# One register load a visit in place of two, in the edge stage of a graph attention layer with a mixture of experts

## The chip, the core and the metric

The kernel runs on one core of one Trainium2 chip. The metric is the device time of one execution in microseconds, smaller is better. TensorE multiplies matrices, VectorE (DVE in the profile) and ScalarE (ACT) work on tiles, GpSimd (POOL) issues the indirect transfers, SyncE (SP) issues the plain ones. Each engine has a sequencer that runs its own stream of instructions in order, register instructions among them; the engines meet through semaphores.

## The reference

There are 6250 nodes with 256 features and 206,250 edges, sorted by their destination. The graph layer is, cut to what matters:

```
z   = einsum('ni,hid->nhd', layernorm(x), W)          # 4 heads of 64
e   = leaky_relu(es[src] + ed[dst])                    # es, ed: z against two vectors
ex  = exp(e - segment_max(e, dst)[dst])
msg = (ex / segment_sum(ex, dst)[dst])[:, :, None] * z[src]
x   = x + segment_sum(msg, dst)
```

Behind it x goes through a second normalisation, a gate that picks 2 of 16 experts for each node, the two experts' feed-forward layers, another normalisation and a residual sum.

## The kernel before

The program has stages one behind the other: a projection (z and the two scores of each node go into a table in HBM), the edge stage, the gate and the sorting of nodes by expert, the experts, and the combination. The change lies in the edge stage, but for one operation in the projection.

In the edge stage the edges stand in chunks of 128, and a **group** is four chunks, 512 edges; there are 403 groups. The nodes stand in 49 tiles of 128. Since the edges are sorted by destination, a group touches one tile or a few that follow one another. A **visit** is a pair of a group and a tile that it touches; there are 451 visits, and most groups have one. Which group and tile a visit has depends on the data, so the projection stage works out tables of one word a visit in one partition: `visit_tile`, `visit_group`, and `visit_word`, which holds at place v the ring place of the group of visit v (its number modulo 8) plus 8 times the tile of visit v - 2.

- GpSimd (line 615) gathers, for each group, four times 128 rows of the table (1040 bytes each) into one of 8 places of `ring`. Before it, `gather` waits until the message of the last visit to the group that had the place is made (line 611, semaphore `b_msg`).
- SyncE loads the destination numbers of pairs of groups, spread over the partitions, into `dst_bc` (line 569), and counts on in `b_group` and `b_rows` as gathers and rows land.
- VectorE's loop goes over the visits with one stage function after the other, each at its own lag: `look_up` (line 735, lag 7) loads `visit_word` into a register; `e_add` (680, lag 6), `e_lrelu`, `e_shift`, `e_clamp` make the argument of the exponential from 128x16 numbers; `make_ST` (line 666, lag 0) makes the transposed one-hot of the destinations, 128x512, from `dst_bc`; `accumulate` (754, lag 9) adds a finished sum to `acc`; `one_hot` (672, lag 7) makes the other one-hot; `message` (740, lag 7) multiplies the gathered rows by the weights. The order of the stages in the loop body is written by hand, and one round of the loop holds 8 visits.
- TensorE runs `destination` (line 822, eight matmul instructions a visit: the scores of the destinations through the transposed one-hot) and `weigh` (line 833, eight a visit: the weighted sum of messages for a tile).
- ScalarE copies scores out of the ring (783), places the destinations relative to the tile (773) and takes the exponentials (790, 792), with two register loads of its own a visit.

`make_ST` and the users of the looked-up word, before:

```
group = dve.value_load(visit_group[0:1, bass.ds(v, 1)], ...)         # make_ST
slot = group & (RING - 1)
dve.wait_ge(b_rows, k * PAIRS + (group >> 1) + 1)
...
word[0] = dve.value_load(visit_word[0:1, bass.ds(v, 1)], ...)        # look_up
slot = word[0] & (RING - 1)                                          # message
tile = (word[0] >> (RING.bit_length() - 1)).with_bounds(...)         # accumulate
```

Of the kernel before, what the change touches and what calls it, by code (L numbers as in the profile page):

```python
# [30 lines left out]
ALU = mybir.AluOpType  # L31
# [5 lines left out]
RING = 8  # L37
# [11 lines left out]
PAD_DST = 1 << 20  # L49
AHEAD = 6  # L50
ZR = 12


def pipeline(eng, count, unroll, head, stages, tail=0, rounds=None):
# [33 lines left out]
def early(item, depth):  # L88

    return isinstance(item, int) and item < depth  # L90


def gnn_moe_kernel(nc, E, x, x_turned, src_cols, dst_cols, dst_flat, dst_last, W, a_src, a_dst, gate_w, gate_b, w1, b1, w2, b2, gamma, beta, out):
# [4 lines left out]
    NT = -(-N // P)  # L98
# [4 lines left out]
    CHUNKS = -(-E // P)  # L103
    GROUPS = -(-CHUNKS // G)
    assert GROUPS * G * P > E
    FULL = E // (G * P)
    VISITS = FULL + NT
    BLOCKS = -(-CHUNKS // P)
# [27 lines left out]
    with whole:  # L136
# [24 lines left out]
        visit_group = sb(graph, "visit_group", [1, VISITS], I32)  # L161
        visit_word = sb(graph, "visit_word", [1, VISITS], I32)
# [45 lines left out]
        a_mod = sem("a_mod"); a_mod_saved = sem("a_mod_saved")  # L208
        a_z = sem("a_z"); a_store = [sem(f"a_store{i}") for i in range(ZR)]
        with ExitStack() as ctx:  # L210
# [18 lines left out]
            npass_f = sb(ctx, "npass_f", [P, 2])  # L229
            z_out = sb(ctx, "z_out", [P, ZR, D + 2 * HEADS])  # L230
            psA = [ps(ctx, f"psA{i}") for i in range(3)]
# [128 lines left out]
            def _(dve):  # L360
                step = stepper(dve, a_vstep)
# [70 lines left out]
                def aside(t, s, r):  # L432

                    if not isinstance(t, int):
                        return
                    if t == EARLY + 3:
                        dve.wait_ge(a_es, EARLY)
                        find_spread(0, 0, EARLY)
                    if t == TABLES:

                        dve.wait_ge(a_last, 16)
                        nc.vector.tensor_copy(last_f[:, :], last_i[:, :]).then_inc(a_last_f, 1)
                        step(nc.vector.tensor_scalar(thr[:, 0:1], iota_p[:, :], float(P), float(P), ALU.mult, ALU.add))
                    if t == TABLES + 3:
                        dve.wait_ge(a_last_ps, 1)
                        step(nc.vector.tensor_scalar(below[:, 2, 0:FULL], psA[0][:, 0:FULL], thr[:, 0:1], None, ALU.is_lt))
                        step(nc.vector.tensor_reduce(thr[:, 1:2], below[:, 2, 0:FULL], AX.X, ALU.add))
                        step(nc.vector.scalar_tensor_tensor(out=thr[:, 2:3], in0=iota_p[:, :], scalar=1.0, in1=thr[:, 1:2], op0=ALU.add, op1=ALU.add))
                        nc.vector.tensor_scalar(below[:, 0, 0:VISITS], iota_f[:, 0:VISITS], thr[:, 2:3], None, ALU.is_ge).then_inc(a_ge, 1)
                        nc.vector.tensor_scalar(below[:, 1, 0:GROUPS], iota_f[:, 0:GROUPS], thr[:, 1:2], None, ALU.is_gt).then_inc(a_ge, 1)  # L450
                    if t == TABLES + 6:
                        dve.wait_ge(a_cnt, 2)
                        step(nc.vector.tensor_scalar(visit_base[:, :], psA[1][:, 0:VISITS], -float(P), None, ALU.mult))
                        step(nc.vector.tensor_copy(visit_tile[:, :], psA[1][0:1, 0:VISITS]))
                        step(nc.vector.scalar_tensor_tensor(out=visit_group[:, :], in0=psA[1][0:1, 0:VISITS], scalar=-1.0,
                                                            in1=iota_f[0:1, 0:VISITS], op0=ALU.mult, op1=ALU.add))
                        step(nc.vector.tensor_scalar(visit_slot[:, :], visit_group[:, :], RING - 1, None, ALU.bitwise_and))
                        step(nc.vector.tensor_copy(visit_word[:, :], visit_slot[:, :]))
                        step(nc.vector.scalar_tensor_tensor(out=visit_word[:, MSG_TO_ACC:VISITS], in0=visit_tile[:, 0:VISITS - MSG_TO_ACC],
                                                            scalar=float(RING), in1=visit_slot[:, MSG_TO_ACC:VISITS], op0=ALU.mult, op1=ALU.add))  # L460
                        step(nc.vector.memset(group_free[:, 0:RING], 0))
                        step(nc.vector.tensor_tensor(group_free[:, RING - 1:GROUPS + 1], psA[2][0:1, 0:GROUPS - RING + 2],
                                                     iota_f[0:1, 0:GROUPS - RING + 2], ALU.add))
                    if t == EARLY + 5:
                        dve.wait_ge(a_edges[0], 16)
                        step(nc.vector.tensor_scalar(dst_mod[:, :], dst_raw[:, :], P - 1, None, ALU.bitwise_and))
                        nc.vector.tensor_copy(dst_mod_h[:, :], dst_mod[:, :]).then_inc(a_mod, 1)
# [65 lines left out]
        with ExitStack() as ctx:  # L533
# [87 lines left out]
            def _(dve):  # L621
                step = stepper(dve, b_vstep)
# [5 lines left out]
                with dve.Fori(0, npass) as k:  # L628
# [5 lines left out]
                    def pass_step(instruction):  # L634
# [8 lines left out]
                                                             in1=pass_tmp[:, :, :], op0=ALU.mult, op1=ALU.max))  # L643
                    pass_step(nc.vector.scalar_tensor_tensor(out=nodes[:, :, HEADS:SH], in0=decided[:, :, :], scalar=FAR,
                                                             in1=pass_tmp[:, :, :], op0=ALU.mult, op1=ALU.add))
# [12 lines left out]
                    base = k * VISITS  # L658

                    def make_ST(v, s, r):  # L660
                        group = dve.value_load(visit_group[0:1, bass.ds(v, 1)], min_val=0, max_val=GROUPS - 1)
                        slot = group & (RING - 1)
                        dve.wait_ge(b_rows, k * PAIRS + (group >> 1) + 1)
                        if not early(v, SR):
                            dve.wait_ge(b_dest, base + v - SR + 1)
                        nc.vector.tensor_scalar(ST[:, s, :], dst_bc[:, bass.ds(slot, 1), :].rearrange("p o f -> p (o f)"), iota_p[:, 0:1], None, ALU.is_equal).then_inc(b_ST, 1)  # L666
# [65 lines left out]
                    word = [None]  # L732

                    def look_up(v, s, r):
                        word[0] = dve.value_load(visit_word[0:1, bass.ds(v, 1)], min_val=0, max_val=RING * NT - 1)

                    def message(v, s, r):
                        slot = word[0] & (RING - 1)
# [6 lines left out]
                    def accumulate(v, s, r):  # L745
                        if isinstance(v, int) and v + MSG_TO_ACC >= VISITS:
                            tile = dve.value_load(visit_tile[0:1, bass.ds(v, 1)], min_val=0, max_val=NT - 1)
                        else:
                            tile = (word[0] >> (RING.bit_length() - 1)).with_bounds(min_val=0, max_val=NT - 1)
                        dve.wait_ge(b_sum, base + v + 1)  # L750
                        if not early(v, 1):
                            dve.wait_ge(b_acc, base + v)
                        at = acc[:, bass.ds(tile, 1), :].rearrange("p o c -> p (o c)")
                        nc.vector.tensor_tensor(at, at, psM[s % 2][:, 0:ROW], ALU.add).then_inc(b_acc, 1)  # L754
# [745 lines left out]
```

## Time and profile before

| | us |
|---|---|
| median of three runs | 3703.1 |
| lowest and highest of them | 3687.6, 3711.0 |
| profiled execution, its own time | 3701.1 |
| its span, first to last instruction | 3699.4 |
| edge stage in it | 95.8 to 2997.0 |

The profile is of one execution. Times are microseconds, mean durations in groups nanoseconds. An engine's idle time ahead of an instruction is given with what ended it; "issue" means that nothing that the profile shows was waited for, and "remote" that the last semaphore update cannot be put down to an instruction. Instructions of the sequencer (an engine's name with a q) don't count as busy time.

### The profile page before, as it was taken

The page shows a single profiled execution, that of the slowest core. Times are in us where ns is not written, and L with a number is a line of the kernel's source. Part 1 is how long each engine was busy: PE and PEld are TensorE (multiplying, and loading weights), DVE is VectorE, ACT ScalarE, POOL GpSimd, SP SyncE. Part 2 cuts the span into 40 slices and gives each one's busy share as a digit, 9 for nine tenths or more (in the row PEclk, how much of TensorE's full clock was granted, in tenths as well). Part 3 has the DMA queues.
Part 4 walks back from the last instruction along what each step waited for, and adds up shares of the span by engine and source line. Part 5 has one row for each costly group of instructions (what it writes and reads, how often), then busy time and mean ns, then how long its engine had stood idle before and what let it go on. Part 6 is the DMA issues. An engine that isn't in the chain of part 4 may idle for free. (4 is left out here: it accounts for less than half of the span.)

```text
span 3699.4 us, 63825 instructions
## 1 busy us (share of the span) xinstructions
PE 2426.8 (66%) x10829; PEld 2053.8 (56%) x10830; DVE 1716.8 (46%) x4828; ACT 753.0 (20%) x2857; POOL 1853.5 (50%) x1949
## 2 busy tenths in 40 slices
PE   5466676666665665656565655565665666799996
PEld 4455565555554554545454554454554546599993
DVE  6344444444444444544444444444444467633335
ACT  4011111111111111111111111111111152355556
POOL 1655555555545555555555555555555520555545
PEclk9676667767777777677767677777767765799999
DMA  7333333333333333333333333333333321463336
GB/s 268 102 92 91 94 88 93 92 89 93 95 86 92 92 92 95 88 93 90 92 91 91 91 94 89 92 92 92 94 90 92 92 84 64 136 197 103 102 101 211
DMA packets 183311, 380.62 MB, mean 103 GB/s; under 512 B 38837, under 2 KB 86880, under 8 KB 182474
## 3 DMA queue, kind: packets, MB, share of 16 engines
q0 software_dynamic: 87744, 243.02, 24.1%
q1 hardware_dynamic: 79656, 122.51, 10.5%
q10 hardware_dynamic: 15842, 14.43, 1.6%
q14 instruction: 57, 0.47, 0.0%
q8 instruction: 12, 0.20, 0.0%
HBM read 345.87 MB, written 33.93 MB: 103 GB/s over the span
## 5 line engine op out<-in xcount | busy, mean ns | idle before, releaser
L615 POOL DMA_INDIRECT ring<-z_table,src_idx x1612 | 1559.7, 968 | 1365.8 <-DVE msg L740 954.8
L833 PE MATMUL psMb<-msg,xs 128*128 128x260 f32 x3608 | 1294.0, 520 | 251.0 <-DVE msg L740 231.9
L822 PEld LDWEIGHTS psEb<-nodes,xs 128*128 128x128 f32 x3608 | 656.8, 261 | 992.1 <-issue 951.1
L822 PE MATMUL psEb<-nodes,xs 128*128 x3608 | 614.6, 298 | 891.1 <-DVE xs L666 660.4
L833 PEld LDWEIGHTS psMb<-msg,xs 128*128 128x128 f32 x3608 | 892.0, 260 | 440.1 <-issue 250.3
L666 DVE TENSOR_SCALAR xs<-dst_bc,iota_p 128x512 f32 x451 | 229.0, 508 | 1073.2 <-issue 729.8
L740 DVE TENSOR_TENSOR msg<-ring,psPb 128x1024 f32<-128x1024 f32 x451 | 548.5, 1216 | 41.1 <-issue 38.8
L790 ACT ACTIVATE msg<-earg 128x16 f32<-128x16 f32 x451 | 97.2, 216 | 1387.5 <-DVE earg L698 1252.3
L672 DVE TENSOR_TENSOR xs<-iota_f,psPb 128x512 f32<-128x512 f32 x451 | 307.2, 681 | 2.1 <-issue 2.1
L773 ACT ACTIVATE psPb<-dst_col,visit_base 128x4 f32 x451 | 120.4, 267 | 651.4 <-issue 645.8
L680 DVE TENSOR_TENSOR earg<-es_edge,psEb 128x16 f32<-128x16 f32 x451 | 75.8, 168 | 342.3 <-issue 329.1
L754 DVE TENSOR_TENSOR acc<-acc,psMb 128x260 f32 x451 | 189.7, 421 | 84.2 <-DMA acc<-in_x_turned_dram 67.5
L1272 PE MATMUL psHd<-xT,w_sb 128*128 128x128 f32 x1728 | 213.8, 278 | 0.0
L1284 PE MATMUL psYd<-w_all,hid 128*128 x864 | 205.9, 382 | 4.5 <-ACT hid L1307 2.4
L1272 PEld LDWEIGHTS psHd<-xT,w_sb 128*128 128x128 f32 x1728 | 204.9, 195 | 0.1
L783 ACT COPY es_edge<-ring 128x16 f32 x451 | 91.8, 204 | 523.2 <-issue 511.9
L1240 POOL DMA_INDIRECT rows_sb<-norm_rows,src_sb x108 | 109.7, 1016 | 175.1 <-DVE src_sb L1317 155.9
L1328 DVE COPY xT<-psXd 128x256 f32<-128x256 f32 x108 | 45.8, 425 | 266.0 <-PE psXd L1262 247.0
L1284 PEld LDWEIGHTS psYd<-w_all,hid 128*128 128x128 f32 x864 | 156.8, 192 | 22.2 <-issue 5.1
L1295 ACT COPY w_sb<-w_all 128x1024 f32 x108 | 112.9, 1045 | 167.5 <-PE psHd L1272 113.6
L1247 POOL DMA_INDIRECT pair_rows<-y_sb,dst_sb x108 | 106.7, 988 | 45.5 <-issue 33.8
L1307 ACT ACTIVATE hid<-psHd,b1T 128x128 f32<-128x128 f32 x432 | 123.1, 368 | 30.4 <-issue 25.4
(209 smaller groups left out, 1413.2 us busy)
## 6 DMA issues: line engine op xcount, KB each, us to landing
dst_bc<-dst_rows SPq DMA_DIRECT2D x202, 256.0 KB
ring<-z_table,src_idx POOLq DMA_INDIRECT x1612
w_all<-in_L_ffn_w_dram SPq DMA_DIRECT2D x32, 512.0 KB
b_sb<-in_L_ffn_b_dram ACTq DMA_DIRECT2D x108, 128.0 KB
got<-pair_rows SPq DMA_DIRECT2D x48, 256.0 KB, 3.8
xs<-in_x_dram SPq DMA_DIRECT2D x5, 1536.0 KB, 10.4
z_table<-z_out SPq DMA_DIRECT2D x49, 130.0 KB, 7.1
norm_rows<-xnc SPq DMA_DIRECT2D x49, 128.0 KB, 1.7
```

Source lines behind the costliest of these rows:

```text
L615: nc.gpsimd.indirect_dma_start(ring[:, s, c, :], None, z_table, bass.IndirectOffsetOnAxis(ap=at, axis=0)).then_inc(b_landed[s], 16)
L666: nc.vector.tensor_scalar(ST[:, s, :], dst_bc[:, bass.ds(slot, 1), :].rearrange("p o f -> p (o f)"), iota_p[:, 0:1], None, ALU.is_equal).t ...
L672: nc.vector.tensor_tensor(S[:, s, :, :], over(iota_f[:, 0:P].unsqueeze(1), [P, G, P]), over(psP[s % 2][:, G * HEADS:G * HEADS + G].unsquee ...
L740: nc.vector.tensor_tensor(msg[:, s, :, 0:D].rearrange("p g (h d) -> p g h d", h=HEADS), ring[:, bass.ds(slot, 1), :, 0:D].rearrange("p o g ...
L754: nc.vector.tensor_tensor(at, at, psM[s % 2][:, 0:ROW], ALU.add).then_inc(b_acc, 1)
L773: nc.scalar.activation(psP[s % 2][:, G * HEADS:G * HEADS + G], dst_col[:, bass.ds(group * G, G)], ACT.Identity, bias=visit_base[:, bass.ds ...
L822: last = nc.tensor.matmul(dest_of(s)[:, c * SH:(c + 1) * SH], ST[:, s, c * P:(c + 1) * P], nodes[:, bass.ds(tile, 1), :].rearrange("p o c ...
L833: last = nc.tensor.matmul(psM[s % 2][:, 0:ROW], S[:, s, c, :], msg[:, s, c, :], start=c == 0, stop=c == G - 1)
L1272: last = nc.tensor.matmul(psH[s % 2][:, f * P:(f + 1) * P], w1_sb[:, s % 2, c, f * P:(f + 1) * P], xT[:, s % 2, c, :], start=c == 0, stop= ...
L1284: last = nc.tensor.matmul(psY[s % 2][:, 0:D], hid[:, s % 2, f, :], w2_f, start=f == 0, stop=f == FC - 1)
L1295: nc.scalar.copy(w1_sb[:, s % 2, :, :].rearrange("p c f -> p (c f)"), w_all[:, bass.ds(e, 1), 0:KD * F].rearrange("p o f -> p (o f)")).the ...
L1307: last = nc.scalar.activation(hid[:, s % 2, f, :], psH[s % 2][:, f * P:(f + 1) * P], ACT.Relu, bias=b1T[:, bass.ds(e, 1), f:f + 1].rearran ...
```

## The change

`visit_word` gets a third part: the group of the visit seven places later, above the tile. `make_ST` works on the visit that is seven ahead of the one looked up in the same turn of the loop, so it takes its group out of the word by a shift, and keeps its own load for the first seven visits alone. The tile now needs a mask beside its shift. One more operation on VectorE in the projection stage puts the group into the word; the words stay below 2^24.

```diff
+SOON = AHEAD + 1
+    TILE_SPAN = 1 << (NT - 1).bit_length()
+    assert GROUPS * RING * TILE_SPAN < 1 << 24
...
+                        step(nc.vector.scalar_tensor_tensor(out=visit_word[:, 0:VISITS - SOON], in0=visit_group[:, SOON:VISITS],
+                                                            scalar=float(RING * TILE_SPAN), in1=visit_word[:, 0:VISITS - SOON], op0=ALU.mult, op1=ALU.add))
...
                     def make_ST(v, s, r):
-                        group = dve.value_load(visit_group[0:1, bass.ds(v, 1)], min_val=0, max_val=GROUPS - 1)
+                        if early(v, SOON):
+                            group = dve.value_load(visit_group[0:1, bass.ds(v, 1)], min_val=0, max_val=GROUPS - 1)
+                        else:
+                            group = (word[0] >> (RING * TILE_SPAN).bit_length() - 1).with_bounds(min_val=0, max_val=GROUPS - 1)
...
-                        word[0] = dve.value_load(visit_word[0:1, bass.ds(v, 1)], min_val=0, max_val=RING * NT - 1)
+                        word[0] = dve.value_load(visit_word[0:1, bass.ds(v, 1)], min_val=0, max_val=GROUPS * RING * TILE_SPAN - 1)
...
-                            tile = (word[0] >> (RING.bit_length() - 1)).with_bounds(min_val=0, max_val=NT - 1)
+                            tile = ((word[0] >> (RING.bit_length() - 1)) & (TILE_SPAN - 1)).with_bounds(min_val=0, max_val=NT - 1)
```

## Rows read from the trace of the kernel before

**Rows 1.** The page's first line: span and instructions.
```profile
span 3699.4 us, 63825 instructions
```
**Rows 2.** Busy time by windows: edge stage, 11.4 us of few operations, 9.1 of many.
```profile
core 0: us, PE busy (x) PEld busy (x) DVE busy (x) ACT busy (x) POOL busy (x), PEclk, DMA share, GB/s
95.80:2997.00 2901.20, 1790.83 (x7134) 1507.21 (x7134) 1324.08 (x3559) 344.97 (x1807) 1542.87 (x1605) 0.71 0.34 92
...
1504.60:1516.00 11.40, 6.67 (x30) 5.58 (x29) 1.35 (x4) 0.47 (x2) 7.09 (x8) 0.80 0.38 103
1516.00:1525.10 9.10, 6.75 (x21) 5.70 (x22) 7.83 (x21) 1.81 (x10) 4.54 (x5) 0.50 0.27 78
```
**Rows 3.** Groups of VectorE, edge stage: count, busy, mean ns, idle ahead.
```profile
L740 DVE TENSOR_TENSOR msg<-ring,psPb 128x1024 f32<-128x1024 f32 x443 | 538.8, 1216 | 41.1 <-issue 38.8 <-ACT psPb L792 2.2
...
L666 DVE TENSOR_SCALAR xs<-dst_bc,iota_p 128x512 f32 x451 | 229.0, 508 | 1073.2 <-issue 729.8 <-remote 322.3 <-SPq L580 20.0
```
**Rows 4.** Groups of GpSimd, 79 to 3000 us.
```profile
L615 POOL DMA_INDIRECT ring<-z_table,src_idx x1612 | 1559.7, 968 | 1365.8 <-DVE msg L740 954.8 <-issue 411.0
```
**Rows 5.** Timeline of GpSimd: start, duration, engine, line, idle time ahead.
```profile
132.35 0.94 POOL L615 DMA_INDIRECT ring<-z_table,src_idx  x1 [4.56 <-DVE msg L740]
...
1498.87 1.20 POOL L615 DMA_INDIRECT ring<-z_table,src_idx  x1 [6.73 <-DVE msg L740]
...
1512.88 0.94 POOL L615 DMA_INDIRECT ring<-z_table,src_idx  x1 [0.30 <-issue]
1519.34 1.14 POOL L615 DMA_INDIRECT ring<-z_table,src_idx  x1 [5.52 <-DVE msg L740]
...
2995.70 0.94 POOL L615 DMA_INDIRECT ring<-z_table,src_idx  x1 [1.67 <-issue]
```
**Rows 6.** Timeline of VectorE, 1500 to 1528 us.
```profile
1506.08 0.17 DVE L680 TENSOR_TENSOR earg<-es_edge,psEb 128x16 f32<-128x16 f32 x1 [0.97 <-issue]
1513.92 0.49 DVE L666 TENSOR_SCALAR xs<-dst_bc,iota_p 128x512 f32 x1 [7.67 <-issue]
...
1518.46 0.17 DVE L680 TENSOR_TENSOR earg<-es_edge,psEb 128x16 f32<-128x16 f32 x1
1519.16 0.49 DVE L666 TENSOR_SCALAR xs<-dst_bc,iota_p 128x512 f32 x1 [0.53 <-SPq L580]
...
1522.54 0.68 DVE L666 TENSOR_SCALAR xs<-dst_bc,iota_p 128x512 f32 x1 [0.51 <-issue]
...
1523.22 0.41 DVE L754 TENSOR_TENSOR acc<-acc,psMb 128x260 f32 x1
```
**Rows 7.** Line 661, whole run: count, ns min/median/max, first and last start.
```profile
L661 DVEq FUSED_REGOPS  x883: 4/191/739, 95.0 to 2995.8; - x177
L661 DVEq TENSOR_LOAD <-visit_group x451: 4/304/737, 94.7 to 2995.4; - x151
L661 DVEq SEQ_ASSERT  x451: 3/23/1423, 95.3 to 2996.0; - x151
```
**Rows 8.** The same, 1516.3 to 1524.5 us.
```profile
L661 DVEq FUSED_REGOPS  x4: 57/127/197, 1517.9 to 1521.7; - x4
L661 DVEq TENSOR_LOAD <-visit_group x2: 299/301/303, 1518.0 to 1521.4; - x2
```
**Rows 9.** The same, 1504.6 to 1515.9 us.
```profile
L661 DVEq FUSED_REGOPS  x2: 698/698/699, 1508.2 to 1509.6; - x2
L661 DVEq TENSOR_LOAD <-visit_group x1: 709/709/709, 1508.9 to 1508.9; - x1
```
**Rows 10.** The same view of lines 735 and 663, whole run.
```profile
L735 DVEq TENSOR_LOAD <-visit_word x451: 5/305/1383, 113.2 to 3025.0; - x151
...
L663 DVEq FUSED_REGOPS  x451: 3/152/1385, 95.3 to 2996.1; - x151
```
**Rows 11.** The same view of line 459, in the projection stage.
```profile
L459 DVE SCALAR_TENSOR_TENSOR visit_word<-visit_tile,visit_slot x1: 616/616/616, 31.2 to 31.2; 1x449 int32<-1x449 int32 x1
```
**Rows 12.** Timeline of TensorE, 1514 to 1526 us.
```profile
1518.77 3.83 PE L833 MATMUL psMb<-msg,xs 128*128 128x260 f32 x8 [2.35 <-DVE msg L740]
1522.39 1.71 PE L822 MATMUL psEb<-nodes,xs 128*128 x8
```
**Rows 13.** DMA queues, 400 to 3000 us: packets, MB, share.
```profile
q14 instruction: 28, 0.23, 0.0%
```

## The prediction

> **What bounds the kernel now.** I read the page first for the span [rows 1], then the table by windows [rows 2]: the edge stage runs from 95.8 to 2997.0 us, 2901 of 3699 us, and everything that the change repeats lies in it. No engine is full there: TensorE works 1791 us, GpSimd 1543, VectorE 1324. So the question is who waits for whom, in a loop of 451 visits and 403 groups.
>
> GpSimd comes next [rows 4, 5]. Its 1612 gathers (four a group) each take 0.95 us and follow one another at 1.25 us as long as a ring place is free, which makes 5.0 us a group and 403 x 5.0 = 2015 us. Its idle time of 1365.8 us is 1612 x 0.30 = 484 us of that rhythm and 882 us of waits for the message (line 740) that frees a place. There are 148 waits of over 1 us; the first, two in the middle and the last stand in [rows 5]. So a cycle has 403 / 148 = 2.72 groups, 13.6 us of gathers and 882 / 148 = 5.96 us of waiting: 19.6 us. The two runs of gathers in the middle begin 20.5 us apart, which is a cycle of three groups.
>
> Then VectorE in order of time [rows 6]. Its visits come in two paces, which I call quick and halting. At 1518 to 1523 us one line 666 follows the other after 3.38 us, with a gap of 0.51 to 0.53 us ahead of line 666. But from line 680 at 1506.08 to line 666 at 1513.92 the engine stands still for 7.67 us, where the same step takes 0.70 us at 1518.46. The table by windows shows the same contrast [rows 2]: 4 operations on tiles in the 11.4 us from 1504.6, 21 in the 9.1 us from 1516.0; a visit has 9 of them. So a halting stretch makes 4 / 9 / 11.4 = 0.039 visits a microsecond, one visit in 25 us. What halts is the sequencer: there every register instruction, not the load alone, starts 0.7 us after the one before [rows 9], while in the quick stretch the load takes 0.30 us and its companions 0.06 and 0.20 [rows 8]. The halting stretch begins 5.7 us after the gathers do (1498.87 to 1504.6) and ends 2.2 us after the last gather (1513.82 to 1516.0). I take it as tied to the gathers. The cause isn't shown by the trace.
>
> This gives a balance. With g groups in a run of gathers, the halting stretch is S = 5.0 g - 5.7 + 2.2 = 5.0 g - 3.5, and the rest of the cycle is quick time F. Before, g = 2.72, S = 10.1, F = 9.5; 451 / 148 = 3.05 visits a cycle, 0.039 x 10.1 = 0.39 of them in the halting stretch, so 2.66 quick ones in 9.5 us: 3.57 us each. That agrees with the 3.38 us read directly plus the loop's longer visits, so the balance holds.
>
> **The change part by part.** *Removed:* the load of `visit_group` in `make_ST`, for all but the first seven visits. It is four sequencer instructions a visit: 883 register instructions, 451 loads and 451 bound checks for 451 visits [rows 7]. In a quick visit they take 0.06 + 0.30 + 0.20 + 0.02 us and the steps between them, some 0.70 us [rows 7, 8], right behind the issue of `e_add`, whose 0.17 us is all that covers them; hence the gap of 0.51 to 0.53 us ahead of line 666. The other load, in `look_up` (line 735) [rows 10], stays. Line 666 carries 1073 us of idle time in the stage [rows 3], and most of it is long stretches, in which four of some ten instructions between `e_add` and line 666 are the load.
>
> *Added:* a shift for the group and a mask for the tile. Each goes into register instructions that exist already (line 663, median 0.15 us [rows 10], and line 754) or makes one more. Bounds: none, or two more instructions of 0.05 to 0.15 us. I take one more. VectorE issues some 31 instructions a visit (22 of the sequencer, counted over lines 661 to 754 in the view of [rows 7], and 9 on tiles); 28 are left, and the bounds are 27 and 29. Ahead of the stage one more operation on 444 words of one partition: 0.62 us by its neighbour [rows 11], once, beside projection work; I count nothing, at most 0.6 us. No DMA, wait or semaphore is moved; the wait on `b_rows` stands where it was, only reached sooner. `look_up` already ran ahead of `make_ST` in the loop body, so the word is there.
>
> *Sum.* A quick visit loses the gap, 0.52 us; I give back 0.05 for the added instruction and for TensorE (below): 3.57 to 3.10. The halting rate goes from 0.039 to 0.039 x 31 / 28 = 0.043. With g unchanged at 2.72: halting visits 0.43, quick ones 3.05 - 0.43 = 2.62 at 3.10 = 8.12 us, cycle 10.1 + 8.12 = 18.2, or 6.70 us a group against 7.21. With g = 3: S = 11.5, 3.36 visits, 0.49 halting, 2.86 x 3.10 = 8.87, cycle 20.4, 6.79 a group. A VectorE that frees places sooner lets GpSimd run a little longer, which gives halting time back; so I take the middle, 6.745: (7.21 - 6.745) x 403 = 187 us. The profiled execution took 3701.1 us, 2 us under the median of 3703.1 of the three runs (3687.6 to 3711.0), so no correction: 3701 - 187 = **3514 us**. What a plain sum would give is more: all four instructions at 0.7 us wherever the sequencer halts. It is not to be had, since a visit finished early starts gathers early, and these bring the next halting stretch.
>
> *Bounds.* Most: the whole 0.72 us off a quick visit (2.85), 27 instructions (0.0448), g = 2.72: 10.1 + 2.60 x 2.85 = 17.5, 6.44 a group, 310 us, 3391. Least: 0.30 off (3.27), no gain in the halting rate, g = 3: 11.5 + 2.91 x 3.27 = 21.0, 7.00 a group, 85 us, 3616. I take the middle because the gap of [rows 6] is itself near 0.5.
>
> Line 735 and its companions run while the message, 1.216 us long, is on the engine, and no gap follows them; behind line 661's the gap of 0.51 to 0.53 us opens [rows 3, 6]. The Trainium skill, "Perfetto Trace Analysis", section Per-engine timelines, says that the sequencer hands an engine instruction to a wait queue and goes on to decode the next, so that register work can run under the engine's work. By that rule alone a load would cost nothing and the sum would be 3701; the trace agrees for line 735 and not for line 661, whose cover is 0.17 us.
>
> **The rivals.** *TensorE holds the accumulation.* In the quick stretch its clock is 0.50, the lower level of 1.2 GHz [rows 2], and it needs 3.83 + 1.71 = 5.5 us a visit [rows 12] against 3.1 on VectorE; `accumulate` comes two visits behind the message. Weighting that ends at 1522.60 is used at 1523.22 [rows 6, 12]: 0.6 us of slack, which two shorter visits eat. The third accumulation of a cycle would then wait some 2 us. Against it: that wait falls where the halting stretch has begun, and TensorE idles there and catches up. If it did cost F its 2 us in every cycle, the 148 cycles would lose 296 us against the 187 gained; but it can't cost more than it returns, since TensorE's own work isn't longer than now: 3665 to 3735, no change.
>
> *The halting stretches belong to the instructions, not to the gathers.* Then they shrink with the count: 148 x 10.1 = 1495 us x 3 / 31 = 145 us, and the quick visits give 2.66 x 148 x 0.47 = 185: 3701 - 330 = 3371. For it: all register instructions slow down alike. Against it: the stretches keep time with the gathers, and the instruction queue moves 28 packets in 2600 us [rows 13]. Beside this stands the Trainium skill, "Runtime: NRT & Kernel Launch", section Instruction fetch mechanics: instructions come in blocks of 16 KiB, and a taken branch out of the window stalls the engine. The trace does not bear it out as the cause: the loop branches once in 8 visits, and the stretches come once in 3.
>
> *The runs of gathers lengthen (slower).* The balance gives 5 + 3.1 x (1.119 - 0.215) - (3.5 - 0.47) / g = 7.80 - 3.03 / g us a group, with 1.119 visits a group. Long runs are bad, since the quick 5.7 us at their start come but once. From g = 5.1 it is slower than 7.21; at the ring's depth, g = 8, 7.42: +85 us, 3786. It happens if the message that frees a fourth place comes before the third group is gathered, 15 us after the start. By then a visit count of 6.5 / 3.1 + 8.5 x 0.043 = 2.5 is made, and 3 or more are needed; so it needs quick visits of some 2.5 us. Unlikely.
>
> *The load isn't what holds line 666.* Part of its idle time could end with the arrival of rows or a bank of TensorE. If 30% did, 0.7 x 187 = 131 us, 3570: inside the range.
>
> **How the numbers follow.** Forecast with its bounds (3391 to 3616) 0.74; stretches that shrink with the instructions 0.09; TensorE holds it, no change, 0.10; longer runs 0.07, of which 0.05 slower by over 1% and 0.02 within it. Faster by over 1% (37 us, about what a measurement of this kernel can tell from no change): 0.74 + 0.09 = 0.83; within 0.12; slower 0.05. The range takes in the forecast's bounds and the second case: 3360 to 3630.
>
> **What would show it.** No load at line 661 in the loop; the gap ahead of line 666 in quick visits near 0 to 0.1 us; quick visits at 2.9 to 3.1 us; GpSimd's waits down from 882 to some 690 us, its work unchanged; 2.7 to 3 groups a run; idle time of line 666 down by more than half, some of it back at line 754. I am wrong if the waits at line 754 grow to 1 us a visit, if runs of four or more groups are common, or if the halting rate falls.

## The result and the profile after

The changed kernel takes 3636.0 us (median of 8 runs, 3632.5 to 3638.3), the kernel before beside it 3702.8 us (8 runs, 3687.6 to 3711.6): a ratio of 0.982 [0.980, 0.984] with its 95% interval. It gains 67 us where 187 were forecast, and the time lies 6 us above the range.

The runs below were made on other chips. The kernel before takes 3631 to 3637 us on four of them, where the change is worth less (0.9925 and 0.989 on two), and 3696 us on the one of the last two runs. So every ratio is to the kernel before on the same chip. Where a number is called a count, it is an own count over the records of the trace and no row of a view.

The page's first line and the table by windows of the edge stage, against [rows 1, 2] (columns as there):

```profile
span 3630.7 us, 62960 instructions
...
core 0: us, PE busy (x) PEld busy (x) DVE busy (x) ACT busy (x) POOL busy (x), PEclk, DMA share, GB/s
95.80:2930.00 2834.20, 1681.12 (x7144) 1430.71 (x7145) 1327.03 (x3562) 345.89 (x1811) 1534.11 (x1607) 0.72 0.35 94
```

The stage takes 2834 us in place of 2901: the whole gain lies in it. VectorE and GpSimd do the same work as before (1327 and 1534 us), so only waiting has shrunk. The groups of GpSimd, against [rows 4]:

```profile
L620 POOL DMA_INDIRECT ring<-z_table,src_idx x1612 | 1548.5, 961 | 1307.1 <-DVE msg L748 875.0 <-issue 432.1
```

Without the 484 us of rhythm its waits are 1307 - 484 = 823 us, against 882 before and 690 forecast. The waits of over 1 us number 148 as before, and groups a run are the same (a run of three stands most often, then one of two).

Now VectorE. First what the new lines 667 (the load, now in the first seven visits alone) and 671 (the register instructions of the group's wait) show, over the stage: instruction, count, nanoseconds min/median/max, first and last start, against [rows 7, 10].

```profile
L667 DVEq TENSOR_LOAD <-visit_group x7: 303/310/714, 95.8 to 103.6; - x7
...
L671 DVEq FUSED_REGOPS  x451: 4/204/730, 96.4 to 2927.5; - x151
```

The load is gone from the loop. By a count over the stage, VectorE issues 28.1 instructions a visit, 30.0 before: four went, and two came. The shift went into line 671; the mask is the two, ahead of the address in `accumulate` (line 762 has 884 of them, line 754 had none). Next, two groups of VectorE before that no row showed so far, and then the three of after that answer to them and to line 666 in [rows 3] (count, busy us, mean ns, idle time ahead and what ended it; whole run):

```profile
L754 DVE TENSOR_TENSOR acc<-acc,psMb 128x260 f32 x451 | 189.7, 421 | 84.2 <-DMA acc<-in_x_turned_dram 67.5 <-PE psMb L833 10.5 <-issue 2.5
L680 DVE TENSOR_TENSOR earg<-es_edge,psEb 128x16 f32<-128x16 f32 x451 | 75.8, 168 | 342.3 <-issue 329.1 <-remote 9.6 <-ACT es_edge L783 3.6
```

```profile
L674 DVE TENSOR_SCALAR xs<-dst_bc,iota_p 128x512 f32 x451 | 221.0, 490 | 428.8 <-issue 416.7 <-remote 8.7 <-PE psEb L830 1.2
L762 DVE TENSOR_TENSOR acc<-acc,psMb 128x260 f32 x451 | 191.8, 425 | 867.7 <-DMA acc<-in_x_turned_dram 718.6 <-PE psMb L841 93.1 <-issue 47.9
L688 DVE TENSOR_TENSOR earg<-es_edge,psEb 128x16 f32<-128x16 f32 x451 | 75.4, 167 | 128.8 <-issue 116.2 <-remote 8.8 <-ACT es_edge L791 3.5
```

This is where the gain went. The idle time of line 666 (now 674) falls from 1073 to 429 us, that of `e_add` (680, now 688) from 342 to 129: 858 us less. That of `accumulate` (754, now 762) rises from 84 to 868: 784 us more. What is left, 74 us, is the gain within a few microseconds. The timeline shows both kinds of wait at line 762 (start, duration, instruction, idle time ahead), against [rows 6]:

```profile
1504.18 0.49 DVE L674 TENSOR_SCALAR xs<-dst_bc,iota_p 128x512 f32 x1
...
1504.87 0.43 DVE L762 TENSOR_TENSOR acc<-acc,psMb 128x260 f32 x1
...
1507.25 0.49 DVE L674 TENSOR_SCALAR xs<-dst_bc,iota_p 128x512 f32 x1
...
1508.50 0.42 DVE L762 TENSOR_TENSOR acc<-acc,psMb 128x260 f32 x1 [0.68 <-issue]
...
1512.89 0.49 DVE L674 TENSOR_SCALAR xs<-dst_bc,iota_p 128x512 f32 x1 [2.00 <-issue]
...
1522.40 0.43 DVE L762 TENSOR_TENSOR acc<-acc,psMb 128x260 f32 x1 [8.50 <-DMA acc<-in_x_turned_dram]
```

From 1504.18 to 1507.25 a visit takes 3.07 us with no gap ahead of line 674: the forecast's quick visit. The next `accumulate` is 0.68 us late, and VectorE stands 8.50 us ahead of the one after that. TensorE at the same time, against [rows 12]:

```profile
1504.36 3.83 PE L841 MATMUL psMb<-msg,xs 128*128 128x260 f32 x8 [9.64 <-DVE msg L748]
1507.99 1.71 PE L830 MATMUL psEb<-nodes,xs 128*128 x8
1509.55 3.81 PE L841 MATMUL psMb<-msg,xs 128*128 128x260 f32 x8
1513.16 1.27 PE L830 MATMUL psEb<-nodes,xs 128*128 x8
```

The weighting that ends at 1508.19 is used at 1508.50: in a quick visit TensorE is now the last to come. The one that ends at 1513.36 by the profile is used at 1522.40. In between VectorE's sequencer takes the step of line 760 at 1515.7 (707 ns) and then nothing until the address of the sum at 1522.1 (two steps, 45 ns each, so no longer halting). The last gather of that run starts at 1518.86 and ends at 1519.81; before, a stretch ended 2.2 us after that [rows 5, 6], and it is 2.3 here. So the wait lasts as long as the halting stretch. The releaser that the view names is not the cause: that transfer loads x ahead of the edge stage.

Who ended these waits is told by the trace's records of semaphore updates, though some are missing (402 for 451 sums). The address step ahead of line 762 carries the wait for TensorE's signal that a sum is done. For the sum used at 1522.40 this signal is recorded at 1522.12, and VectorE goes on 0.02 us later. By a count over the stage, 206 waits at line 762, with 812 of its 868 us, end within 0.08 us of such a signal, in nine cycles of ten; in the kernel before it is 45 waits with 73 us. So VectorE stands there for TensorE's signal; it doesn't leave a signal unread. And in a halting stretch these signals come together at its end, in both kernels. In the runs from 140 to 2800 us, 222 weightings end by the profile between 6 us after a run of gathers begins and 2 us after its last gather, but 43 signals are recorded there and 230 in the next microsecond. Before, it was 216 weightings, 57 signals and 209. So the late signal was there already; before, VectorE seldom reached it ahead of the stretch's end, and its idle time stood at line 666.

### The profile page after: what moved, and what is told of

It is laid out like the page before. It is cut to its first block and busy times, and to the rows that moved or that the text cites. A ratio compares the mean times of both kernels' runs of the same rounds, so it can differ in the third digit from the quotient of the medians.

```text
span 3630.7 us, 62960 instructions
## 1 busy us (share of the span) xinstructions
PE 2311.7 (64%) x10829; PEld 1972.9 (54%) x10830; DVE 1719.6 (47%) x4829; ACT 752.2 (21%) x2857; POOL 1842.2 (51%) x1949
## 5 line engine op out<-in xcount | busy, mean ns | idle before, releaser
L841 PE MATMUL psMb<-msg,xs 128*128 128x260 f32 x3608 | 1277.3, 515 | 896.4 <-DVE msg L748 889.4
L830 PEld LDWEIGHTS psEb<-nodes,xs 128*128 128x128 f32 x3608 | 587.1, 232 | 364.6 <-issue 320.4
L830 PE MATMUL psEb<-nodes,xs 128*128 x3608 | 532.9, 274 | 291.8 <-issue 214.2
L674 DVE TENSOR_SCALAR xs<-dst_bc,iota_p 128x512 f32 x451 | 221.0, 490 | 428.8 <-issue 416.7
```

What stands on the lines that cost most here:

```text
L830: last = nc.tensor.matmul(dest_of(s)[:, c * SH:(c + 1) * SH], ST[:, s, c * P:(c + 1) * P], nodes[:, bass.ds(tile, 1), :].rearrange("p o c ...
L841: last = nc.tensor.matmul(psM[s % 2][:, 0:ROW], S[:, s, c, :], msg[:, s, c, :], start=c == 0, stop=c == G - 1)
```

## The experiments

The theory: the wait of line 762 for TensorE took the gain; give `accumulate` more slack, and the change is worth what the quick visit promised. The rival: the wait is only the place at which VectorE stands anyway while the gathers halt it; take it away, and the idle time returns elsewhere and nothing is gained. Each edit that gives slack, but for two of them put together, was also made on the kernel before, where the theory has no gain.

**Accumulate later in the visit** (changed kernel, then the one before):

```diff
-   (accumulate, AHEAD + 1 + MSG_TO_ACC), (e_shift, AHEAD), (one_hot, AHEAD + 1), (e_clamp, AHEAD), (message, AHEAD + 1)
+   (e_shift, AHEAD), (one_hot, AHEAD + 1), (e_clamp, AHEAD), (accumulate, AHEAD + 1 + MSG_TO_ACC), (message, AHEAD + 1)
```

> The changed kernel with the accumulation moved four places later in VectorE's loop body, to just ahead of the message: some 0.9 us later in a visit, and still ahead of the message that TensorE waits for. Theory A, TensorE's weighting (3.83 us at the lower clock) ends after the shorter visit wants it, and that took the gain: the waits ahead of the accumulation in quick visits (121 of them, 92 us) go, quick visits fall from 3.36 to about 3.0 us and the time to about 3540. Theory B, the cycle of gathers and halting stretch fixes the time, whatever a quick visit takes: 3636, within 15 us. Theory C, the reordering itself costs cover elsewhere: 3660 or more.

> The kernel before with the same move of the accumulation alone, the control of the run above. Theory A: before, VectorE hardly waited for TensorE in quick visits (8 waits, 6 us), so nothing is to be had: 3703, within 20 us. If the move by itself is worth something, as where the halting stretch stands over other instructions, this falls by as much as the run above falls against the changed kernel.

Measured: 3548.7 us, 0.977 [0.975, 0.980], on the changed kernel; 3659.9 us, 1.008 [1.005, 1.011], on the one before. Line 762 idles 201 us, 187 of them still for TensorE's signal, and quick visits take 3.3 us where 3.0 were expected (counts): this order takes the wait away in part. The order by itself costs 0.8%; the change and the order together gain 2.3%, against 0.75 to 1.1% of the change alone on two other chips.

**Half the weighting** (changed, then before; half of the edges are left out of the sums):

```diff
-                        for c in range(G):
+                        for c in range(G // 2):
...
-                                                    start=c == 0, stop=c == G - 1)
+                                                    start=c == 0, stop=c == G // 2 - 1)
```

> The changed kernel with TensorE's weighting over two of the four chunks of a group; half of the edges are left out of the sums, so only the edge stage is compared. TensorE's part of a visit falls from 5.5 to 3.6 us at the lower clock. Theory A: waits ahead of the accumulation in quick visits go, quick visits fall to about 3.0 us, the edge stage from 2834 to about 2730. Theory B: it stays within 15 us of 2834.

> The kernel before with the same halved weighting (half of the edges are left out of the sums), the control. Theory A: the edge stage stays within 20 us of 2901, since VectorE did not wait for TensorE there. If TensorE slows VectorE in some other way, as by the clock or by a shared memory, it falls as much as the run above.

Measured: 3514.8 us, 0.967 [0.965, 0.970], and 3626.5 us, 0.998 [0.996, 0.999]. This is the cleanest pair: no instruction of VectorE moves, and TensorE's mean granted clock is the same in both (0.58, against 0.75 with the whole weighting). Before the change half of the weighting is worth 0.2%, with it 2.2 to 2.5% (0.967 against the 0.989 and 0.9925 of the changed kernel itself, on two other chips). What is left at line 762 in the changed one is named "issue" for the most part, and by the count of signals only 4 us of it end with TensorE's:

```profile
L762 DVE TENSOR_TENSOR acc<-acc,psMb 128x260 f32 x451 | 191.7, 425 | 448.0 <-issue 380.4 <-DMA acc<-in_x_turned_dram 56.6 <-PE psMb L841 2.5
```

**The load kept, the changed kernel again, and another order** (the first edit leaves the new word and its mask, but loads `visit_group` in every visit; the last two move `accumulate` behind `e_shift`, `one_hot` in its place):

```diff
-                        if early(v, SOON):
+                        if True:
```

```diff
-   (accumulate, AHEAD + 1 + MSG_TO_ACC), (e_shift, AHEAD), (one_hot, AHEAD + 1),
+   (one_hot, AHEAD + 1), (e_shift, AHEAD), (accumulate, AHEAD + 1 + MSG_TO_ACC),
```

> The changed kernel, but the transposed one-hot loads its group itself in every visit, as before; the longer word and the mask of the tile stay. It prices what the change adds without what it removes. The mask is two more register instructions a visit (32 in place of 30 on VectorE), 0.07 us each in a quick visit, where they stand ahead of the accumulation. Theory A, the gain was taken at the accumulation by TensorE, and the mask is a small part: 0 to 20 us over the kernel before. Theory D, the mask's register work itself delays the accumulation and took most of the gain: 60 us or more over it.

> The changed kernel, unaltered, on the chip of the other runs of this call, whose kernel before may differ by chip. Every theory: the ratio of 0.982 to the kernel before holds within 0.004.

> The changed kernel with the accumulation and the second one-hot in each other's place, so that the accumulation comes some 0.8 us later in a visit and something still stands between each small operation and the next that needs it. Theory A: TensorE's weighting is done by then, the waits in quick visits go, quick visits fall from 3.36 to about 3.05 us; the time falls against the unaltered changed kernel by 40 to 100 us (the lower number if the halting stretches come sooner in exchange, as with the halved weighting). Theory B, the cycle fixes the time: within 12 us of it.

> The kernel before with the same swap, the control. Theory A: VectorE hardly waited for TensorE here, so the time stays within 15 us of the kernel before. If the new order is better by itself, it falls by as much as the run above does.

Measured: load kept 3664.4 us, 1.011 [1.005, 1.017], with a wide spread (3644 to 3690); the changed kernel 3601.9, 0.9925 [0.990, 0.995]; swapped with the change 3545.3, 0.977 [0.975, 0.980]; swapped without it 3713.5, 1.0225 [1.020, 1.025]. So the new word with its mask is not free: it costs some 1%, more than the 0 to 20 us of the one forecast and less than the 60 of the other, and the removal of the load gives some 2% against that. With the load back in place and the mask kept, line 762 idles 151 us. The swap on the kernel before was expected to leave it within 15 us and is no neutral edit: it costs 82 us, and `e_add` idles 584 us there. With the change the same order gains, so this pair agrees with the theory but can't size it. In the changed kernel line 762 idles 1064 us here, in its swapped form 236.

**One more visit between message and accumulation** (changed kernel; the kernel before again; with the swapped order as well; and, on another chip, the kernel before with it):

```diff
-MSG_TO_ACC = 2
+MSG_TO_ACC = 3
```

> The changed kernel with the accumulation three visits behind the message in place of two, at its old place in the loop body. Theory E: the gain went to one new wait, of the accumulation for TensorE, both in quick visits (3.83 us of weighting) and in the halting stretches, where TensorE's completions reach VectorE only at the end of the stretch, so that VectorE stands there where it ran on through the load's instructions before. With a visit more of slack both go: quick visits near 3.0 us, idle time ahead of the accumulation from some 870 us to under 250, the time 60 us or more under the changed kernel (about 3540). Rival: the weighting of the visit after next now waits for the accumulation, as there are two banks of sums; then TensorE falls back and the time rises by 50 us or more.

> The kernel before, unaltered, for a profile from the chip of this call. Ratio 1.000 within 0.004. If Theory E holds, its idle time ahead of the accumulation is under 120 us, and VectorE issues more instructions a microsecond in halting stretches than the changed kernel does.

> The changed kernel with both: the accumulation three visits behind the message, and in the place of the second one-hot, which comes ahead of it. Theory E: once the wait is gone the second step adds little, within 20 us of the run with three visits alone. If each step alone leaves part of the wait, this is the best of all, about 3520.

> The kernel before with the accumulation three visits behind the message, the control of the lag of three. Theory E: before, VectorE waited little ahead of the accumulation (182 us of idle time on this kind of chip), so the time falls by at most 30 us, to a ratio of 0.992 to 1.003. If the lag is better by itself, the ratio is near 0.975, as it was with the change.

> The changed kernel, unaltered, once more, on the chip of this call: a ratio between the two seen, 0.982 and 0.9925.

Measured: with the change 3515.8 us, 0.9675 [0.965, 0.970]; without it 3638.9, 1.0003 [0.999, 1.002]; with the swap as well 3522.1, 0.970 [0.968, 0.972]; the kernel before again 1.0007 [0.9995, 1.002]; the changed kernel a third time 3599.1, 0.989 [0.987, 0.991]. The timeline of VectorE with the change and the lag of 3:

```profile
1512.94 0.49 DVE L674 TENSOR_SCALAR xs<-dst_bc,iota_p 128x512 f32 x1 [4.80 <-issue]
...
1516.00 0.49 DVE L674 TENSOR_SCALAR xs<-dst_bc,iota_p 128x512 f32 x1
...
1518.85 0.48 DVE L674 TENSOR_SCALAR xs<-dst_bc,iota_p 128x512 f32 x1
```

and its groups (VectorE's line 762, GpSimd's gathers):

```profile
L762 DVE TENSOR_TENSOR acc<-acc,psMb 128x260 f32 x451 | 191.8, 425 | 511.8 <-issue 399.5 <-DMA acc<-in_x_turned_dram 97.7 <-PE psMb L841 2.0
...
L620 POOL DMA_INDIRECT ring<-z_table,src_idx x1612 | 1551.6, 963 | 1192.3 <-DVE msg L748 764.2 <-issue 428.0
```

Quick visits follow one another after 2.85 to 3.06 us with no gap. GpSimd's waits are 1192 - 484 = 708 us, close to the 690 forecast. Line 762 still idles, but for "issue", as its register steps halt like all others. The view gives TensorE 2 us of it, and the 98 us under the old transfer's name can be TensorE's too; by the count of signals TensorE ends 40 us, where it is 990 us in the changed kernel (its third run). The rival falls: the lag is worth nothing on the kernel before, and 2.2 to 2.5 points of ratio with the change. The version with the lag of 3 beats both kernels, and its edit is one number.

**The tile on top of the word** (lag of 3; the tile then needs a shift alone, and the group a shift and a mask):

```diff
-                            group = (word[0] >> (RING * TILE_SPAN).bit_length() - 1).with_bounds(min_val=0, max_val=GROUPS - 1)
+                            group = ((word[0] >> RING.bit_length() - 1) & (GROUP_SPAN - 1)).with_bounds(min_val=0, max_val=GROUPS - 1)
...
-                            tile = ((word[0] >> (RING.bit_length() - 1)) & (TILE_SPAN - 1)).with_bounds(min_val=0, max_val=NT - 1)
+                            tile = (word[0] >> ((RING * GROUP_SPAN).bit_length() - 1)).with_bounds(min_val=0, max_val=NT - 1)
```

> The lag of three visits with the word's parts in another order, the tile on top and the group in the middle, so that the mask falls on the group ahead of the transposed one-hot and not on the tile ahead of the accumulation. If the two register instructions ahead of the accumulation cost something of their own, 10 to 30 us under the lag of three alone (ratio near 0.962); if not, the same within 8 us (0.9675).

Measured: 3523.8 us, 0.969 [0.966, 0.971], no different from the lag of 3 with the mask on the tile. Idle time moves with the mask, from line 762 (512 to 259 us) to line 674 (462 to 716).

**What the halting stretches hang on.** Half the bytes in each gather, and half the gathers (both on the kernel before); then a break of GpSimd after every second gather, with two memsets, or every fourth, with four (both on the version with the lag of 3; the third diff is the first of them). The first two leave out half of the features and half of the edges:

```diff
-                            nc.gpsimd.indirect_dma_start(ring[:, s, c, :], None, z_table,
+                            nc.gpsimd.indirect_dma_start(ring[:, s, c, 0:ROW // 2], None, z_half,
...
+                    z_half = z_table.rearrange("n (h c) -> (n h) c", h=2)
```

```diff
-                        for c in range(G):
+                        for c in range(G // 2):
```

```diff
+                            if c % 2 == 1:
+                                for _ in range(2):
+                                    idled[0] += 1
+                                    nc.gpsimd.memset(idle[:, :], 0.0).then_inc(b_idle, 1)
+                                    pool.wait_ge(b_idle, idled[0])
```

> The kernel before with gathers of 520 bytes a row in place of 1040 (the first half of a row of a table read as twice as many rows), the rest of the ring set to zero once; so half of the features and the scores of the sources are left out, and only the edge stage is compared. It asks what the halting stretches hang on. If on the bytes of the gathers, they shrink by half or vanish and the stage falls by 300 us or more. If on the number of gathers, rows or instructions, the stage stays within 40 us of the kernel before on this chip.

> The kernel before with two gathers a group in place of four, the ring set to zero once; half of the edges are left out, and only the edge stage is compared. GpSimd's work falls from 5.0 to 2.5 us a group, with the same bytes and rows a gather. If the halting stretches hang on the gathers, their total falls by at least half and the stage by 500 us or more, towards 451 quick visits of 3.6 us and what is left of the stretches. If they hang on VectorE's and ScalarE's instructions, the total of the stretches stays and the stage falls by under 150 us.

> The lag of three visits, and on GpSimd a break of some 0.6 us (two small fills of an unused tile, each waited for) after every second gather: 6.2 us a group of its own work in place of 5.0, 2500 us in all, under the edge stage's 2740. If the halting stretches come from long unbroken runs of gathers, they vanish as with half the gathers, and the time falls by 100 us or more against 3516 to 3524 of the lag alone. If they come from gathers faster than some rate, whatever their grouping, they stay, and the time is the same or up to 60 us longer.

> The same with a break of some 1.2 us after every fourth gather, the same total. If unbroken runs matter and 5 us is already too long a run (the stretches begin 4.9 to 5.8 us after a run does), this one keeps part of the stretches and lies between the run above and the lag alone. If the rate matters, the same as the run above within 15 us.

Measured, half the bytes: 3647.5 us, 1.004 [1.003, 1.006]. The gathers' queue over 400 to 2900 us (packets, MB, share of the engines' time), there and in the kernel before on the same chip:

```profile
q0 software_dynamic: 45090, 93.87, 17.6%
```

```profile
q0 software_dynamic: 67692, 187.84, 28.4%
```

Half the bytes and two thirds of the packets moved, and nothing is gained; line 666 (there 668) idles 1032 us, in the other 1037. So the bytes are not what halts VectorE.

Half the gathers: 2417.7 us, 0.665 [0.663, 0.667]. Of the halting stretches some 15 us remain on VectorE, by a count of its slowed steps. GpSimd and VectorE in order of time:

```profile
801.93 0.95 POOL L615 DMA_INDIRECT ring<-z_table,src_idx  x1 [1.03 <-DVE msg L741]
803.19 0.95 POOL L615 DMA_INDIRECT ring<-z_table,src_idx  x1 [0.31 <-issue]
805.54 1.13 POOL L615 DMA_INDIRECT ring<-z_table,src_idx  x1 [1.40 <-DVE msg L741]
```

```profile
805.36 0.49 DVE L667 TENSOR_SCALAR xs<-dst_bc,iota_p 128x512 f32 x1 [0.53 <-issue]
...
808.75 0.49 DVE L667 TENSOR_SCALAR xs<-dst_bc,iota_p 128x512 f32 x1 [0.51 <-PE psEb L823]
```

Here GpSimd waits for a place every two gathers, never starts a long run, and VectorE goes at its quick pace the whole stage with the load still in it: 3.4 us here, 3.6 us a visit on the mean of the stage, as the quick visits of the kernel before.

Breaks: 3692.3 us, 0.999 [0.998, 1.000], by two, and 3684.9, 0.9965 [0.995, 0.998], by four. The stretches are all but gone (some 3 and 20 us by count), yet the time is that of the kernel before, where 100 us less than with the lag alone were expected. By four, GpSimd in order of time and VectorE's costliest wait:

```profile
1499.39 0.95 POOL L623 DMA_INDIRECT ring<-z_table,src_idx  x1 [1.42 <-issue]
...
1503.15 0.95 POOL L623 DMA_INDIRECT ring<-z_table,src_idx  x1 [0.30 <-issue]
1504.10 1.01 POOL L628 MEMSET idle<- 128x128 f32 x4
1506.54 0.95 POOL L623 DMA_INDIRECT ring<-z_table,src_idx  x1 [1.43 <-issue]
```

```profile
L696 DVE TENSOR_TENSOR earg<-es_edge,psEb 128x16 f32<-128x16 f32 x451 | 76.7, 170 | 1287.4 <-ACT es_edge L799 1186.9 <-PE psEb L838 99.5 <-issue 0.4
```

A break takes 1.01 us and 1.43 behind it, where 1.2 us had been reckoned with, so a group takes 1506.54 - 1499.39 = 7.15 us, and 403 x 7.15 = 2881 us: GpSimd now sets the pace by itself, and VectorE waits 1287 us for rows at `e_add`. A shorter break was not tried. It would have to leave a group well under the 6.74 us that it takes with the lag of 3 alone (line 674 starts from 97.4 to 2815.6 there, 2718 / 403).

## Why the prediction missed

**The bound held.** The loop of VectorE and GpSimd, the two paces and the cycles are as told: 148 cycles before and after, the median gap ahead of line 666 in quick visits down from 0.60 us to nothing (a count), undisturbed quick visits of 3.07 us where 2.9 to 3.1 were named, 28.1 instructions a visit against 28 (though from 30.0, where the forecast had 31), idle time of line 666 down by 60%.

**The failing step** is "I give back 0.05 for the added instruction and for TensorE", with the reason by which the rival was put aside: that its wait "falls where the halting stretch has begun, and TensorE idles there and catches up". Both halves failed. In the quick visits TensorE, whose weighting takes 3.83 us, came last in about 120 visits and took 92 us. The mean quick visit (a count, from message to message where no halting step lies between) went from 3.63 us (260 of them) to 3.36 (some 280), a gain of 0.27 in place of 0.47; by the prediction's own 2.66 x 148 visits that is 79 us of gain not had. In the halting stretches the wait was not harmless either, and TensorE did not catch up there: its signals came at the stretch's end, and 113 waits of over 2 us at line 762, with 741 us, end with one of them. They stand in the place of the register steps that the change had taken out, so fewer instructions bought no better halting pace. Counted by the instructions that VectorE starts from 5.7 us after a run of gathers begins to 2.2 us after it ends, over those of a visit, this pace is 0.044 visits a microsecond before and 0.043 after on the first chip. On three others it is 0.052 before and 0.040 and 0.042 after, so there it fell, which was one of the prediction's signs of being wrong. Without the wait it rises about as 31 / 28 says, which is 11%: with the lag of 3 it is 0.059 against 0.052 of the kernel before, with half the weighting 0.057 against 0.054 of the kernel before with that edit. In the forecast that term was worth 0.04 visits a cycle, some 18 us. Some 20 of the 120 us that are missing are assigned to neither.

**The mechanism is shown**, not argued. Halving the weighting and lengthening the lag both take this wait away, each is worth nothing or next to it to the kernel before (0.998 and 1.0003) and 2 to 2.5 points to the changed one. In the two, quick visits are 3.1 us (a count), the 3.10 of the forecast.

**The rival named it and mispriced it.** It said "no change", 3665 to 3735, with a chance of 0.10. It took the wait at some 2 us a cycle, and it was 812 / 148 = 5.5. It came in nine cycles of ten but took away most of the gain, not all. The rival had the cause of the wait right; the prediction took the wait to be free in the halting stretches, where most of it fell. And the mark that was to show the forecast wrong, waits of 1 us a visit at line 754, showed: 868 / 451 = 1.9 us. Of the other three nothing is seen: the stretches don't shrink with the instructions (some 1400 us in all before and after, from the first to the last slowed step of VectorE, ScalarE or SyncE, with 6% fewer), the runs of gathers don't lengthen, and the load was what held line 666, whose gap in quick visits is gone.

**A second term is off even without that wait.** With the lag of 3 the change gives 115 us (3631 to 3516), not 187. The quick visits are as forecast, but the halting stretch begins 4.9 us after the gathers do instead of 5.8, and by the count above all stretches together grow from some 1350 us (the kernel before on the same chip) to some 1540. The balance held this onset constant; it moves by almost 1 us when VectorE is quicker, and 148 x 0.9 = 133 us of halting time is an estimate of that. Why the onset moves isn't known, and no run tests it alone.

**The added mask.** The prediction put it into the 0.05. With the load kept the new word costs 1.1% [0.5, 1.7], or 41 us: some 0.1 us a visit, more than the whole 0.05. It was counted as one instruction and is two. Whether it is paid in the quick visits or in the halting stretches, where an instruction starts 0.7 us after the one before, no run separates.

**What isn't settled** is why TensorE's signal comes only at the end of the halting stretch. By the profile the weighting was over at 1513.36, and its signal is recorded at 1522.12; whether the matrices were done later, or only their signal came later, no record tells. The Trainium skill, "Perfetto Trace Analysis", section Tensor Engine Instruction (MATMUL, LD_WEIGHTS), says that the end of a matmul in the profile is estimated. The 8.8 us from that end to the signal would agree with an end that is put too early, and no run here shows how far an estimate is off.

## What to carry to other kernels

Before an engine's visit is shortened, look at the next signal that it waits for and how long that signal lies ready: 0.6 us of slack [rows 6, 12] were less than the 0.9 us by which two visits were to shrink. A stall that falls where the engine stands anyway is not free: it can take up exactly the time that the change set free, and idle time then moves between lines while the sum of it hardly falls. The remedy was here one number, a lag of 3 in place of 2, worth nothing without the change and 2% with it, so a change and the slack that it needs have to be tried together.

## What the runs showed of the hardware

- Gathers in an unbroken run of over some 5 us slow the sequencers of VectorE, ScalarE and SyncE alike to one instruction in 0.7 us, for some 1400 of the 2901 us of the stage. Those of TensorE and GpSimd are not slowed: in the kernel before, 966 of the 9468 recorded steps of VectorE's sequencer took 0.6 to 0.8 us, against 5 of 4086 on TensorE and none of 1880 on GpSimd (counts). But TensorE's signals that a sum is done come together as the stretch ends. It is not the bytes (half of them: 1.004) nor the load (with half the gathers the stretches are gone and the load stays). Breaks after two or four gathers remove them as well. What in the gathers does it isn't settled.
- The granted TensorE clock on the mean of the run is 0.746 in the kernel before, 0.918 with half the gathers, where the stage has no halting stretches, and 0.58 with half the weighting.
- The same kernel takes 3631 us on some chips and 3703 us on others, 2% apart, and the change is worth 1.8% on the one and 0.75 to 1.1% on the others. A gain of 1% measured on one chip is not to be carried to another.
